# The spectra of the long filters are made in the second to fifth attention chunk instead of the third to sixth

**Profile.** How to read it: one execution, slowest core, us unless ns; L and a number is a source line. 1 busy time by engine, 2 the same in 40 slices (tenths; PEclk the granted TensorE clock), 3 DMA queues, 4 the chain that set the end, 5 groups by cost and what they waited for, 6 DMA issues and landing times.

```text
span 487.6 us, 15753 instructions; the slowest of 8 cores (481.3 to 487.6 us)
## 1 busy us (share of the span) xinstructions
PE 417.2 (86%) x6223; PEld 325.9 (67%) x6223; DVE 335.3 (69%) x558; ACT 283.7 (58%) x451; POOL 146.8 (30%) x162
## 2 busy tenths in 40 slices
PE   0578778786977989888789897999999999999997
PEld 0466667675766556555544343888888888888876
DVE  3773786777485677788878858677776777777502
ACT  0266757666635657764669827466666576666412
POOL 7139998786400471111207950000000000000000
PEclk9999989999799889999799997899999999999999
DMA  3500343334000007999795667888899999990002
GB/s 92 199 1 3 90 132 91 89 93 129 5 4 3 21 2 225 275 276 276 164 181 191 206 187 167 165 173 167 160 161 161 163 171 181 170 156 1 1 4 84
DMA packets 49528, 61.17 MB, mean 125 GB/s; under 512 B 5838, under 2 KB 44336, under 8 KB 47152
## 3 DMA queue, kind: packets, MB, share of 16 engines
q1 hardware_dynamic: 48880, 60.15, 54.1%
q10 hardware_dynamic: 576, 0.01, 0.1%
HBM read 40.23 MB, written 19.92 MB: 123 GB/s over the span
## 4 chain that ended last, share of the span: by engine, by line
PE 48%; DVE 9%; issue 5%; ACT 3%; POOL 2%; POOLq 0%; DVEq 0%; ACTq 0%
PE psZT L1674 26%; PE psS L1656 5%; PE psZT L1656 3%; PE psS L1542 2%; PE psZT L1695 2%; PE psZT L1449 2%; DVE shared L2138 1%; PE psZT L1415 1%; PE psZT L1480 1%; PE psZT L1397 1%; PE psS L1433 1%; DVE red L1921 1%; PE psZT L1404 1%; DVE f_m L1991 1%; DVE red L1914 1%
## 5 line engine op out<-in xcount | busy, mean ns | idle before, releaser
L1674 PE MATMUL psZT<-shared,M 128*128 128x256 f16 x1152 | 142.0, 274 | 0.6 <-DVE shared L2138 0.6
L1674 PEld LDWEIGHTS psZT<-shared,M 128*128 128x128 f16 x1152 | 112.9, 98 | 15.8 <-issue 1.3
L2138 DVE SCALAR_TENSOR_TENSOR shared<-psS,scales,shared 128x1024 f16<-128x1024 f32 x64 | 81.3, 1282 | 31.4 <-ACT shared L1878 31.2
L1878 ACT ACTIVATE shared<-psS,scales 128x1024 f16<-128x1024 f32 x64 | 70.8, 1114 | 46.9 <-PE psS L1656 33.2
L2138 DVE SCALAR_TENSOR_TENSOR shared<-psZT,scales,shared 128x1024 f16<-128x1024 f32 x32 | 41.0, 1282 | 14.7 <-ACT shared L1878 14.6
L1878 ACT ACTIVATE shared<-psZT,scales 128x1024 f16<-128x1024 f32 x32 | 35.6, 1114 | 20.6 <-PE psZT L1656 14.8
L740 ACT ACTIVATE win<-psX 100x512 f32<-100x512 f32 x64 | 35.0, 592 | 20.5 <-PE psX L608 20.5
L1363 POOL TENSOR_SCALAR_AFFINE_SELECT shared<-shared 64x1024 f32<-64x1024 f32 x16 | 19.3, 1208 | 75.0 <-ACT shared L1734 74.3
L941 DVE COPY wide<-psW 100x1024 f32<-100x1024 f32 (+1 forms) x32 | 33.8, 1086 | 11.3 <-PE psW L592 11.2
L1656 PE MATMUL psS<-filt_room,U 96*128 96x256 f16 x256 | 39.9, 280 | 1.5 <-DVE shared L2138 1.1
L608 PE MATMUL psX<-weights,strip 128*100 128x128 f32 x256 | 36.7, 289 | 4.1 <-ACT win L740 3.2
(11 more groups left out here) (251 smaller groups left out, 727.7 us busy)
## 6 DMA issues: line engine op xcount, KB each, us to landing
filt<-filt_room SPq DMA_DIRECT2D x16, 768.0 KB, 7.9
filt_room<-filt SPq DMA_DIRECT2D x48, 256.0 KB, 6.4
raw<-m_raw SPq DMA_DIRECT2D x16, 512.0 KB, 3.6
filt_room<-filt SPq DMA_DIRECT2D x48, 128.0 KB, 5.6
ufreq<-shared SPq DMA_DIRECT2D x48, 128.0 KB, 2.2
U<-ufreq SPq DMA_DIRECT2D x48, 128.0 KB, 3.1
U<-ufreq SPq DMA_DIRECT2D x48, 64.0 KB, 3.9
X<-x SPq DMA_DIRECT2D x4, 512.0 KB, 9.9
```

Source lines behind the costliest of these rows:

```text
L1674: last = nc.tensor.matmul(psZ[:, s, 0:2 * XS], M[:, mh, q, k * P:(k + 1) * P], Y[:, s, yh, q, 2 * k:2 * k + 2].rearrange("p r x -> p (r x) ...
L1878: nc.scalar.activation(dst, src, ACT.Copy, scale=scales[:, 0:1]).then_inc(y_hi, 1)
L2138: nc.vector.scalar_tensor_tensor(out=low, in0=src, scalar=scales[:, 0:1], in1=high, op0=ALU.mult, op1=ALU.subtract).then_inc(y_lo, 1)
```

**Starting point.**

| | before |
|---|---|
| time, median of 3 runs | 494.41 us (490.73 to 497.99) |
| time of the profiled execution | 489.14 us |
| its span, slowest core (core 7) | 487.6 us |
| spans of the 8 cores | 481.3 to 487.6 us |
| busy: PE, DVE, ACT, POOL | 417.2, 335.3, 283.7, 146.8 us |
| window 191 to 202 us: PE, DVE, ACT busy | 10.15, 8.48, 7.42 us |
| window 213 to 228 us: PE, DVE, ACT busy | 12.92, 11.15, 10.46 us |
| chain that ended last, attention (157 to 245 us) | passes PE, DVE and ACT in turn |

**Task.**

```python
x = x + conv(group_norm(x), w_reduce, b_reduce, w_span, b_span)
t = to_tokens(x)
# windows of 64 tokens, 4 heads
q, k, v = split(ln(t) @ w_qkv.T)
t = t + softmax(causal(q @ k.T * scale)) @ v @ w_proj.T + b_proj
# phi: 16 filters over the 4096 tokens
Vf = rfft(phi, n=8192)
Uf = rfft(ln(t), n=8192)
...
U_plus = irfft(Vf * Uf)[:sl]
out = einsum('btkd,k,kde->bte', U_plus, sigma ** 0.25, M_phi_plus)
...
```

**Modification.** The filters' parts 2n and 2n+1 are made in step 1+n instead of 2+n, each half is searched one step earlier, and the two maxima are joined one step earlier. The first products now also wait for the scaled filters, which in the kernel before were always ready by then.

```diff
-            HALVES_AT = {4: 0, 6: 1}
+            HALVES_AT = {3: 0, 5: 1}
 ...
-            FIRST_FILTERS = 2
+            FIRST_FILTERS = 1
             FILTERS_AT = {FIRST_FILTERS + n: (2 * n, 2 * n + 1) for n in range(4)}
 ...
                     def filter_products(n):
                         wh, sh, ri, bank, _ = filter_part(n)
                         pe.wait_ge(s_out, FIRST_FILTERS + 1 + n // 2)
+                        if n == 0:
+                            pe.wait_ge(phi_scaled, 1)
                         for j in range(3):
 ...
-                        if i == ALL - 2:
+                        if i == ALL - 3:
                             largest_bin()
```

**After the run.** Run time went up by 1.2%.

The changed kernel is slower: ratio to the kernel before 1.0119, 95% interval 1.009 to 1.0149; medians of 20 executions each are 499.91 us and 497.0 us. So the two traces show where time went, but their difference (9.9 us) is larger than the measured one (2.9 us by the medians).

The account below looks back on a forecast made before the run. The prediction took a loop of scores waiting for the previous step's spectra, not one engine, as the bound; -3.6 + 2.6 - 0.5 made about -1.5 us of 494.4, so 493 us, range 488.5 to 497.5.

Parts of the forecast that it names:

- the loads of the spectra: Start of the long convolution: its chain runs through the tap products, not through loads of filters; no term in the sum.
- 12.01 + 8.38 - 2 x 8.38: Last attention steps: step 5 becomes a step without spectra, so two steps take 8.38 us each, saving 3.6 us.
- way to a slower kernel: TensorE's first products take twice as long in step 1 and step 5 gains nothing: some 4 us slower, 498 us.
- the search's new place: The 2.27 us search leaves the last step but one for the one before: at most 1 us gained.
- the front: First attention steps: making spectra in step 1 delays the scores of chunk 3 by 3.2 us, or 2 if shorter.
- free the banks near 177 us: Front: two low parts, some 1.8 us by estimate, free the banks for the scores of chunk 2 near 177.
- the spectra in DRAM sooner: Spectra reach DRAM earlier, but the long convolution's starting chain does not run through loads of filters; no size given.
- the loop of scores and spectra: Attention steps: scores wait for the low part of the previous step's spectra, in the same banks; 11.15 us a loop.
- the scores of chunk 3 near 188 us: Front: a loop of 11.15 us puts these scores at 188.1, where they were at 184.89.

**Why the prediction was wrong.**

It said 493 us, some 0.3% faster, 488.5 to 497.5; the kernel became 1.19% slower by the ratio, and its median is 499.9 us. (Part of the absolute miss is the base: over 20 executions the kernel before had a median of 497.0 us, not 494.4.)

**The main cause was no term of the sum.** The prediction put the loads of the spectra at nothing, since the chain at the start of the long convolution does not wait for them. That step failed: the loads held up the fetch of TensorE's instructions, and TensorE ran out of them. It reaches the end of the weighing of chunk 5 8.4 us (mean) after the first load of the spectra is issued, where it was 2.6 us; its next 16384 B of instructions then start only when the burst of loads is nearly over, and it stands still for 4.6 us a core instead of 0.4. With the searches and spectra left as changed and only half of that burst held back, the ratio fell from 1.0119 to 1.0001 (0.9959 to 1.0043). With all of it held it fell to 1.0064 (the medians then are 498.80 us and 498.97 for the kernel before), while the same holding in the kernel before did nothing (1.001). The changed kernel was not run again beside these. That the loads delay the fetch is shown: the packet begins 5.8 to 9.7 us after the start of the weighing of chunk 5, and 0.9 to 1.8 us after it in three kernels with all loads held. How the DMA engines order the two is not. The Trainium skill, "Runtime: NRT & Kernel Launch", section "Instruction fetch mechanics", says that a block of 16 KiB (256 instructions) is fetched by the sequencer's own DMA queue while the one before runs, and that crossing its border is mostly hidden. The trace agrees on the size of the packets; here the border was not hidden, 2.3 to 6.2 us. The Trainium skill, "DMA: Bandwidth & Descriptors", section "Queues, rings and completion order", says that an engine takes turns between its queues packet by packet. In the 12.9 us in which the loads' queue held the engines at 102.3% no instruction packet began, so such turns are not to be seen there.

In the traces the gap is not the whole. The stretch from the first scores to the forward transform grew by 7.4 us (87.1 to 94.5); the scores of chunk 7, ahead of the gap, already come 5.5 us late, by the two terms that follow, and a kernel without any gap (loads held, and one addition on VectorE put earlier) kept 4.5 of the 7.4 us. Its median, 499.45 us beside 498.97, does not show them. The trace of the kernel before is of an execution faster than all its 20 timed ones, so how much of them is the change's stays open.

**The step of the sum that failed: "12.01 + 8.38 - 2 x 8.38", that the last steps, which no longer make spectra, save 3.6 us.** From the scores of chunk 4 to those of chunk 7 the changed kernel lost some 1 us instead (33.2 us, not 32.1). The 12.01 was not saved: it was the step with the first search, and that search moved one step ahead with the spectra, so that the step from the scores of chunk 4 to those of 5 grew from 11.1 to 12.7 us. Of the two steps without spectra that were to take 8.38 us, the first did, on all cores (8.4). The second took 12.1 us. VectorE had two matrix roundings (1.41 us) and the second search (2.27 us) in a row in step 5, so the addition that frees the bank for the values of chunk 7 came 3.00 us late on all eight cores, and TensorE went on at a granted clock of 0.52. With the search put back (and the loads held) that step took 8.3 to 8.6 us. The prediction named this as part of its way to a slower kernel, at 498 us, and gave the search's new place "at most 1 us gained". It was not the main cause: the searches moved alone gave a ratio of 0.9965. With the second search put back alone the ratio, 1.0135 (0.9982 to 1.0288), is too wide to judge by, but the trace still took 94.7 us up to the transform.

**A term mis-sized: the front, put at 2 to 3.2 us.** The scores of chunk 2 come 14.9 us after the first scores, not 10.4: 4.5 us. The spectra do free the banks near 177 us, as said, and on the core whose rows I read, the slowest, the scores of chunk 3 come 3.1 us later after the first scores. But there the step from scores 2 to 3 took 12.8 us in the kernel before and 11.4 after; on six of eight cores it took 11.3 before, and on four of these nothing of the 4.5 us came back (11.3 to 11.4 after, 9.9 on the other two). With the second search back and the loads held, some 2 us of the time up to the transform remained.

**A term that did not come: the spectra in DRAM sooner.** The stores still began at 185.88 us (184.81) and ran 40 us, so the loads started only 1.4 us sooner after the first scores. The prediction looked whether the loads are waited for, and not at what they would run beside.

**Right:** the loop of scores and spectra as the bound (11.2 us a step after, as before), the scores of chunk 3 near 188 us (188.77).

**Open:** why in some executions, of kernels with the same TensorE program, gaps of the same kind open in earlier steps beside the stores (3.4 to 5.0 us a core in three profiles of the experiments, none in another); and how the loss divides among the fetch, the search and the front, which do not add up.

**What to carry to other kernels.**

Ask of a change on the schedule not only who waits for a transfer, but what else needs the DMA engines then: an engine with many short instructions needs its own instructions fetched, and a burst of loads ahead of that fetch (3 MB here) can be a stall (2.3 to 6.2 us here) that no semaphore shows. Look for "issue" gaps at the same instruction on all cores. When work is moved to another step, add up every engine's list of that step, and read step times from all cores, not from the slowest alone.

**What the runs showed of the hardware.**

- Instruction packets of 16384 B for TensorE took 0.9 to 1.9 us from start to landing in the attention steps of the changed kernel, but one began 2.06 us after TensorE had stopped, and TensorE went on 1.7 us after it landed (250.21 to 251.89; 1.4 to 1.9 us on the eight cores).
- With all loads held such a packet began 0.9 to 1.8 us after the weighing of chunk 5 had started, and behind 3 MB of loads 5.8 to 9.7 us after it.
- After a stretch of 2 us without a matmul the granted clock was 0.52 in the next 2 us; behind the wait of 3.00 us, what takes 1.15 us took 1.97 (1.39 to 1.98 on the eight cores).
